# An fp32 feature-crossing matmul on one core: VectorE's drains stand three units behind instead of two

## The chip, the cores and the metric

The kernel runs on one core of one Trainium2 chip. The metric is the device time of one execution in microseconds; three executions of the kernel before gave 876.68, 878.67 and 880.71, with a median of 878.67 us. One further execution was profiled, and all rows here are of that one.

## The reference

`x` is 512 x 64. All products of two columns and of three columns of `x` are appended to it (64 + 2016 + 41664 = 43744 features), and the result is multiplied by `W` (43744 x 512); a layer norm and a relu follow. In fp32:

```
pw = x[:, pairs[:, 0]] * x[:, pairs[:, 1]]
tp = x[:, trips[:, 0]] * x[:, trips[:, 1]] * x[:, trips[:, 2]]
feats = concatenate([x, pw, tp], axis=1)
h = feats @ W + b
hn = (h - mean(h)) * rsqrt(var(h) + 1e-5) * gamma + beta
y = relu(hn)
```

## The kernel before, in words

**What is multiplied.** The triples that begin with column i are x[:, i] times a tail of the list of pairs. So W's rows of one i (a group) are multiplied by tiles of 128 pair products, which all groups share, the result stands in PSUM, and x[:, i] comes in only when it is read out: `drain` (L929 to L937) does acc = psum * scale + acc for 128 x 512 elements of one PSUM bank, one VectorE instruction (L934), with column i of `x` as the scale. Two large groups may be taken together (`joined_pair`, L277), with fewer block products P1 to P7 and sums and differences of blocks of W in their place (`add`, L924). Rows that fit in neither way are packed into 36 tiles at the end.

**Units.** All work on W is a list of 328 units, `UNITS`. A unit is one tile for 4 banks (in groups) or one or two chunks for 2 banks (in pairs); with two chunks, or as a tile, it is 12 TensorE matmuls, with one chunk 6. fp32 values are split into two halves, so each product is three matmuls (L1020 to L1022: hi by hi, hi by lo, lo by hi). For each unit ScalarE copies W to `w_hi` (L833), VectorE subtracts to `w_lo` (L907, `split_lo`), and TensorE multiplies. `w_hi` and `w_lo` are a ring of 8 places of 512 columns: a unit of two chunks takes two of them, so ScalarE's copy of such a unit waits until TensorE has done the unit some four before (`ring_free`).

**Stages.** The head is units 0 to 34: 15 groups, whose last units are 1, 3, 5, 7, 9, 12, 15, 19, 22, 24, 26, 27, 28, 31 and 34; the groups of 27 and of 28 are one unit each. Their banks alternate, 4 to 7 and 0 to 3. Units 35 to 267 are 13 joined pairs and one plain group between them (unit 105). The first pair (35 to 44) has two chunks, the others three to six. Units 268 to 327 are the packed tiles with three more pairs of two chunks.

**VectorE's order** is written out by hand (L948 on): for each unit u first the products due there (`multiply`, L879), the sums of a chunk (`sums_of`, L889 to L894), the low halves of feature tiles (`build_lo`, L900), then `split_lo(u)`, then the differences of W that unit u+2 needs (`add`), and then all drains whose unit plus lead is at most u. A drain waits for TensorE to finish its unit (`w_used`). Everything behind it on VectorE waits with it. TensorE waits for `lo_ready` of each unit, and, where a unit opens a bank or adds to one that was just read, for the drains of that bank (`bank_free`, counted in `drained`). The work ahead of `split_lo(u)` at the end of the head is: for unit 26 the sums for chunk 4; for 27 a product; for 28 a product and the low half of K5; for 29 the low half of S4; for 30 the sums for chunk 5; for 33 the low half of S5.

**The other queues.** ScalarE's `load_head` (L796) loads W for the head's groups when `split_lo` of the group four before is done; its order is by units too. SyncE's `gather` (L677) fetches factors for `multiply` four products ahead, waiting for VectorE's products, and loads W for the pairs when the places were split.

Of the kernel before, what the change touches and what calls it, by code (L numbers as in the profile page):

```python
# [41 lines left out]
def tiles_of(i):  # L42
    return PT if i < 0 else n_pairs(i) // P
# [76 lines left out]
BANK = {"P1": 0, "P6": 0, "P7": 0, "P5": 2, "P3": 2, "P2": 4, "P4": 6}  # L120
SOURCE = {"P1": "B11", "P5": "B12", "P2": "B21", "P6": "B12", "P3": "B22", "P7": "B11", "P4": "B12"}
OPENS = ("P1", "P5", "P2")
ONE = D
# [69 lines left out]
def chunks_of(q):  # L193
    return min(CHUNKS, *(tiles_of(g) // 2 for g in JOINED[q]))
# [25 lines left out]
def add_load(kind, slots, **what):  # L220
    KIND_COUNT[kind] = KIND_COUNT.get(kind, 0) + 1
    LOADS.append(Load(kind, len(UNITS), tuple(slots), count=KIND_COUNT[kind],
                      after_lo=max(_slot_lo[s] for s in slots), after_t=max(_slot_t[s] for s in slots), **what))
    return len(LOADS) - 1


def add_unit(what, load, raw, width, **more):
    at = _ring_at[0]
    if at + width > RING:
        at = 0  # L230
    users = [u for u in _ring_user[at:at + width] if u is not None]
    unit = Unit(what, load, raw, width, ring=at, ring_free=max(users, default=-1) + 1, **more)
    unit.bank_free = tuple(_bank_drain[b] if unit.opens else 0 for b in unit.banks)
    for s in range(at, at + width):
        _ring_user[s] = len(UNITS)
    _ring_at[0] = (at + width) % RING
    UNITS.append(unit)
    return len(UNITS) - 1


def add_drain(unit, bank, m, column, lead=2):
    DRAINS.append(Drain(unit, bank, m, column, lead))
    _bank_drain[bank] = len(DRAINS)


def widths(n):
    return [(k, min(2, n - k)) for k in range(0, n, 2)]


def plain_group(number, i, lo, hi, slots, first):  # L250

    n = hi - lo + 1
    load = add_load(f"G{number % 4}", slots, group=i, e=hi, n=n)
    banks = tuple(range(first, first + BT))

    order = list(range(n)) if lo > 1 else list(range(n - 1, -1, -1))
    for k in order:
        u = add_unit("tile", load, slots[k], 1, tiles=(hi - k,), banks=banks, opens=k == order[0])
    for s in slots:
        _slot_lo[s] = u + 1  # L260
    for m in range(BT):
        add_drain(u, first + m, m, ONE if i < 0 else i)


_regions = {"B11": 0, "B12": CHUNKS, "B21": 2 * CHUNKS, "B22": 3 * CHUNKS}
for _n, (_i, _lo, _hi) in enumerate(HEAD):
    _s0 = CHUNKS * (_n % 4)

    plain_group(_n, _i, _lo, _hi, list(range(_s0, _s0 + _hi - _lo + 1)), 4 * ((_n + len(HEAD)) % 2))
    if _n == ALONE_GROUPS - 1:  # L270
        ALONE_END = len(UNITS)
# [5 lines left out]
def joined_pair(_q):  # L277
    global _regions, _t_count
    _i, _k = JOINED[_q]
    _c = chunks_of(_q)  # L280
    _extra = min(tiles_of(_i), CAP) - 2 * _c
    SUM[_q] = D + 1 + _q
    PAIR_FIRST.append(len(UNITS))
    _shift = 3 if _c == 2 else 0
    if 0 < _q < BIG and chunks_of(_q - 1) > 2:
        _regions = {"B11": _regions["B22"], "B12": _regions["B21"], "B21": _regions["B11"], "B22": _regions["B12"]}
    _at = {kind: base + _shift for kind, base in _regions.items()} if _q < BIG else LATE_AT
    _load = {}
    for _kind, _g in (("B11", _i), ("B12", _k), ("B21", _i), ("B22", _k)):
        _load[_kind] = add_load(_kind, range(_at[_kind], _at[_kind] + _c), group=_g, chunks=_c)  # L290
    _places = [CHUNKS * (n + 1) - 1 for n in range(_extra)] if _q < BIG else LATE_EXTRA[:_extra]
    if _extra:
        _load["E"] = add_load("E", _places, group=_i, e=2 * _c + _extra, n=_extra)
    _last = {}
    _split = {}
    for _what in ("P1", "P5", "P2", "P6", "P3", "P7", "E", "P4"):
        if _what == "E":
            for _n in range(_extra):
                _u = add_unit("tile", _load["E"], _places[_extra - 1 - _n], 1, tiles=(2 * _c + 1 + _n,),
                              banks=(4, 5, 6, 7), opens=False)  # L300
                if _n == 0:
                    UNITS[_u].bank_free = (0, 0, *_bank_drain[6:8])
                _last["E"] = _u
            continue
        for _at0, _w in widths(_c):
            _raw = _at[SOURCE[_what]] + _at0
            _u = add_unit(_what, _load[SOURCE[_what]], _raw, _w, chunk=_c - _at0,
                          banks=(BANK[_what], BANK[_what] + 1),
                          opens=_at0 == 0 and (_what in OPENS or (_what == "P4" and not _extra)))
            _split[_what, _at0] = _u  # L310
            if _what in ("P6", "P7", "P3") and _at0 == 0:
                UNITS[_u].bank_free = tuple(_bank_drain[b] for b in UNITS[_u].banks)
            _last[_what] = _u
        if _q == BIG - 1:
            LAST_PAIR[_what] = len(UNITS)

        for _of, _done, _half, _col in (("P1", "P1", 0, _i), ("P5", "P5", 1, _k), ("P6", "P6", 0, _k),
                                        ("P3", "P3", 0, _k), ("P7", "P7", 1, SUM[_q])):
            if _done == _what:
                for _m in range(2):  # L320
                    add_drain(_last[_of], BANK[_of] + _m, 2 * _half + _m, ONE if _col < 0 else _col)
        if _what == ("P7" if _extra else "P2") and not _extra:
            for _m in range(2):
                add_drain(_last["P2"], 4 + _m, _m, ONE if _i < 0 else _i)
    if _extra:
        for _m in range(2):
            add_drain(_last["E"], 4 + _m, _m, ONE if _i < 0 else _i)
    for _m in range(2):
        add_drain(_last["P4"], 6 + _m, 2 + _m, ONE if _i < 0 else _i)

    for _what, _of, _to, _other, _lo in (("T1", "P5", "B12", "B11", None), ("T2", "P6", "B12", "B22", "P5"),
                                         ("T3", "P7", "B11", "B12", "P1"), ("T4", "P4", "B12", "B21", "P6")):
        for _at0, _w in widths(_c):
            _add = Add(_what, _q, _at[_to] + _at0, _at[_other] + _at0, _w, unit=_split[_of, _at0])
            _add.lo = 0 if _lo is None else _split[_lo, _at0] + 1
            _add.loads = {"T1": (_load["B11"], _load["B12"]), "T2": (_load["B22"],), "T3": (),
                          "T4": (_load["B21"],)}[_what]

            if _what in ("T3", "T4"):
                _add.after = UNITS[_split["P6" if _what == "T3" else "P7", _at0]].t  # L340
            _t_count += 1
            UNITS[_split[_of, _at0]].t = _t_count
            ADDS.append(_add)
    for _kind, _of in (("B11", "P7"), ("B12", "P4"), ("B22", "P3")):
        for _s in range(_at[_kind], _at[_kind] + _c):
            _slot_lo[_s] = _last[_of] + 1
    for _s in range(_at["B21"], _at["B21"] + _c):
        _slot_lo[_s], _slot_t[_s] = _last["P2"] + 1, _t_count
    for _s in _places:
        _slot_lo[_s] = _last["E"] + 1  # L350


for _q in range(BIG):
    joined_pair(_q)
    if _q in BETWEEN:
        _g, _lo, _hi = BETWEEN[_q]
        plain_group(len(HEAD) + _q, _g, _lo, _hi, [RAW - 1], 4)
# [7 lines left out]
for _n in range(PACKS):  # L365
    _s = _n % RINGS
    _stretch, _within = divmod(_n, STRETCH)
    _bank = FINAL_BANK if _stretch == len(JOINED) - BIG else BT
    PACK_UNIT[_n] = len(UNITS)
    _load0 = add_load(f"K{_n % 8}", [_s], pack=_n)  # L370
    _u = add_unit("pack", _load0, _s, 1, pack=_n, banks=tuple(range(_bank, _bank + BT)), opens=_within == 0)
    _slot_lo[_s] = _u + 1
    if _within == STRETCH - 1 and _bank != FINAL_BANK:
        for _m in range(BT):
            add_drain(_u, _bank + _m, _m, ONE, 3)
        joined_pair(BIG + _stretch)
# [741 lines left out]
```

## Time and profile before

| | |
|---|---|
| median of three executions | 878.67 us |
| profiled execution | 876.86 us |
| its span, first to last instruction | 874.8 us |
| TensorE matmuls busy | 858.7 us (98%) |
| VectorE busy | 752.5 us (86%) |
| ScalarE busy | 323.0 us (37%) |
| data moved | 141.40 MB, mean 162 GB/s |

The profiled execution's own time lies 2.06 us over its span, and 1.81 us below the median. Matmuls overlap: a row lasts 0.39 us, while the next starts 0.22 to 0.23 us after it, and the ends are modelled. So an idle time given for TensorE leaves out 0.16 us of what was lost.

### The profile page before, as it was taken

How to read it: one execution, taken by the hardware profiler on the slowest of the kernel's cores; microseconds unless marked ns; L12 is line 12 of the kernel's file. 1: busy time of each engine (PE TensorE's matmuls, PEld its weight loads, DVE VectorE, ACT ScalarE, POOL GpSimd, SP SyncE). 2: the span in 40 equal slices, each digit the busy share in tenths (PEclk: the TensorE clock that was granted, in tenths of full speed). 3: DMA queues.
4: the chain of work that ended last, by engine and by line, in shares of the span. 5: the costliest groups of instructions: out<-in, count | busy, mean ns of one | idle time of the engine just before them, and what ended most of it. 6: DMA issues, size and time to landing. Idle time of an engine off the chain costs nothing.

```text
span 874.8 us, 10621 instructions
## 1 busy us (share of the span) xinstructions
PE 858.7 (98%) x3742; PEld 704.5 (81%) x3742; DVE 752.5 (86%) x923; ACT 323.0 (37%) x376; POOL 5.6 (1%) x23
## 2 busy tenths in 40 slices
PE   9999899999999999999999999999999999999996
PEld 6778687878888788888888888888888888787885
DVE  5998998999898989889988898898988958687796
ACT  3433234334343334333333333333344524242431
POOL 2000000000000000000000000000000000000000
PEclk9999999999999999999999999999999999999999
DMA  9969311414364565653919439174281362818501
GB/s 266 284 206 312 90 73 36 157 48 157 115 196 155 178 227 174 235 151 125 308 60 320 137 113 320 53 256 131 97 321 47 97 194 67 247 59 265 140 1 48
DMA packets 78141, 141.40 MB, mean 162 GB/s; under 512 B 9321, under 2 KB 9577, under 8 KB 78089
## 3 DMA queue, kind: packets, MB, share of 16 engines
q1 hardware_dynamic: 65833, 117.86, 42.3%
q10 hardware_dynamic: 12256, 22.88, 7.7%
q8 instruction: 29, 0.48, 0.2%
q14 instruction: 23, 0.19, 0.1%
HBM read 126.09 MB, written 14.61 MB: 161 GB/s over the span
## 4 chain that ended last, share of the span: by engine, by line
PE 85%; DVE 10%; issue 3%; DMA 1%; ACT 0%; DVEq 0%; ACTq 0%
PE psum L1020 28%; PE psum L1022 28%; PE psum L1021 28%; DVE acc L934 5%; DVE w_lo L907 3%; DVE a_lo L900 1%; DVE w_raw L924 1%; DMA w_raw<-w 1%; PE psum L1040 1%; DVE prod L879 0%; PE psum L1045 0%; ACT w_hi L833 0%; DVE sums L892 0%; DVE sums L890 0%; DVE sums L889 0%
## 5 line engine op out<-in xcount | busy, mean ns | idle before, releaser
L1020 PE MATMUL psum<-w_hi,a_hi 128*128 128x512 f32 x1234 | 481.7, 390 | 7.0 <-DVE w_lo L907 4.1
L1021 PE MATMUL psum<-w_lo,a_hi 128*128 128x512 f32 x1234 | 480.2, 389 | 0.0
L1022 PE MATMUL psum<-w_hi,a_lo 128*128 128x512 f32 x1234 | 480.2, 389 | 0.0
L833 ACT CAST w_hi<-w_raw 128x1024 fp32r<-128x1024 f32 (+1 forms) x328 | 286.0, 890 | 486.2 <-DVE w_raw L924 208.4
L907 DVE TENSOR_TENSOR w_lo<-w_raw,w_hi 128x1024 fp32r<-128x1024 f32 (+1 forms) x328 | 328.4, 1018 | 38.8 <-ACT w_hi L833 37.5
L1020 PEld LDWEIGHTS psum<-w_hi,a_hi 128*128 128x128 f32 x1234 | 231.6, 188 | 61.0 <-DVE w_lo L907 9.6
L1022 PEld LDWEIGHTS psum<-w_hi,a_lo 128*128 128x128 f32 x1234 | 231.6, 188 | 48.3
L1021 PEld LDWEIGHTS psum<-w_lo,a_hi 128*128 128x128 f32 x1234 | 231.7, 188 | 47.4
L934 DVE SCALAR_TENSOR_TENSOR acc<-psum,scale,acc 128x512 f32<-128x512 f32 x296 | 206.9, 747 | 65.7 <-PE psum L1022 65.4
L924 DVE TENSOR_TENSOR w_raw<-w_raw 128x1024 f32<-128x1024 f32 (+1 forms) x136 | 155.4, 1143 | 3.2 <-DMA w_raw<-w 2.8
L879 DVE TENSOR_TENSOR prod<-left,right 128x512 f32<-128x512 f32 (+1 forms) x50 | 34.3, 685 | 0.0
L788 ACT CAST a_hi<-prod 128x1024 fp32r<-128x1024 f32 (+1 forms) x9 | 7.8, 862 | 17.7 <-DVE prod L879 17.6
L788 ACT CAST a_hi<-sums 128x1024 fp32r<-128x1024 f32 x6 | 6.3, 1051 | 21.1 <-DVE sums L894 21.1
L900 DVE TENSOR_TENSOR a_lo<-left,a_hi 128x1024 fp32r<-128x1024 f32 (+2 forms) x11 | 12.3, 1127 | 0.0
L788 ACT CAST a_hi<-left 128x1024 fp32r<-128x1024 f32 (+2 forms) x11 | 10.6, 970 | 0.0
L900 DVE TENSOR_TENSOR a_lo<-right,a_hi 128x1024 fp32r<-128x1024 f32 x8 | 9.8, 1222 | 0.0
L900 DVE TENSOR_TENSOR a_lo<-prod,a_hi 128x1024 fp32r<-128x1024 f32 (+1 forms) x9 | 8.8, 981 | 0.0
L788 ACT CAST a_hi<-right 128x1024 fp32r<-128x1024 f32 x8 | 8.4, 1048 | 0.0
L900 DVE TENSOR_TENSOR a_lo<-sums,a_hi 128x1024 fp32r<-128x1024 f32 x6 | 7.3, 1220 | 0.0
L985 DVE TENSOR_TENSOR acc<-psum,acc 128x512 f32<-128x512 f32 x4 | 2.7, 687 | 4.7 <-PE psum L1022 4.7
L1005 PE MATMUL psum<-w_lo 128*128 128x512 f32 x8 | 3.8, 649 | 1.9 <-DVE w_lo L941 1.9
L840 ACT ACTIVATE small<-small 128x1 f32<-128x1 f32 x4 | 0.8, 204 | 13.0 <-DVE small L988 13.0
(47 smaller groups left out, 70.9 us busy)
## 6 DMA issues: line engine op xcount, KB each, us to landing
w_raw<-w SPq DMA_DIRECT2D x16, 1536.0 KB, 9.4
w_raw<-w SPq DMA_DIRECT2D x12, 1024.0 KB, 6.2
w_raw<-w SPq DMA_DIRECT2D x14, 768.0 KB, 5.0
w_raw<-w SPq DMA_DIRECT2D x8, 1280.0 KB, 7.2
w_raw<-w SPq DMA_DIRECT2D x18, 512.0 KB, 6.9
q_list<-prod ACTq DMA_DIRECT2D x35, 256.0 KB, 3.3
left<-q_list SPq DMA_DIRECT2D x9, 512.0 KB, 9.3
p_list<-prod ACTq DMA_DIRECT2D x16, 256.0 KB, 6.1
```

The lines of the kernel that those rows point to most:

```text
L788: last = nc.scalar.copy(hi, src)
L833: nc.scalar.copy(w_hi[0:rows, unit.ring:unit.ring + unit.width, :], w_raw[0:rows, unit.raw:unit.raw + unit.width, :]).then_inc(hi_ready, 1)
L879: nc.vector.tensor_tensor(prod[0:rows, prod_slot(f), :], left[0:rows, s, :], right[0:rows, s, :], ALU.mult).then_inc(prod_ready, 1)
L900: last = nc.vector.tensor_tensor(lo, src, hi.bitcast(F32), ALU.subtract)
L907: nc.vector.tensor_tensor(w_lo[0:rows, unit.ring:unit.ring + unit.width, :], w_raw[0:rows, unit.raw:unit.raw + unit.width, :], w_hi[0:rows ...
L924: nc.vector.tensor_tensor(to, first, second, ALU.subtract).then_inc(t_ready, 1)
L934: nc.vector.scalar_tensor_tensor(out=acc[:, at.m, :], in0=psum[:, at.bank, :], scalar=scale[:, at.m, at.column:at.column + 1], in1=acc[:, ...
L1005: nc.tensor.matmul(psum[:, SELECT_BANK + 3, :], warm[:, 0:P], warm, start=True, stop=True)
L1020: nc.tensor.matmul(psum[:, bank, :], hi, wh, start=start, stop=False, skip_group_check=True)
L1021: nc.tensor.matmul(psum[:, bank, :], hi, wl, start=False, stop=False, skip_group_check=True)
L1022: return nc.tensor.matmul(psum[:, bank, :], lo, wh, start=False, stop=stop, skip_group_check=True)
L1040: nc.tensor.matmul(psum[:, unit.banks[m], :], columns(hi, m), wk[:, unit.ring, :], start=unit.opens and k == 0, stop=False, skip_group_che ...
```

## The change

The drains of the head's groups (and of the single group, unit 105), and those of the joined pairs with three or more chunks, get a lead of 3 in place of 2. They stand behind `split_lo` of the third unit after their own, with all that stands ahead of that. No instruction is added or taken away, on any engine. The pairs of two chunks keep a lead of 2, and the packed tiles keep the 3 that they had.

```diff
@@ plain_group
     for m in range(BT):
-        add_drain(u, first + m, m, ONE if i < 0 else i)
+        add_drain(u, first + m, m, ONE if i < 0 else i, 3)
@@ joined_pair
+    _lead = 3 if _c > 2 else 2
...
                 for _m in range(2):
-                    add_drain(_last[_of], BANK[_of] + _m, 2 * _half + _m, ONE if _col < 0 else _col)
+                    add_drain(_last[_of], BANK[_of] + _m, 2 * _half + _m, ONE if _col < 0 else _col, _lead)
...
-                add_drain(_last["P2"], 4 + _m, _m, ONE if _i < 0 else _i)
+                add_drain(_last["P2"], 4 + _m, _m, ONE if _i < 0 else _i, _lead)
...
-            add_drain(_last["E"], 4 + _m, _m, ONE if _i < 0 else _i)
+            add_drain(_last["E"], 4 + _m, _m, ONE if _i < 0 else _i, _lead)
...
-        add_drain(_last["P4"], 6 + _m, 2 + _m, ONE if _i < 0 else _i)
+        add_drain(_last["P4"], 6 + _m, 2 + _m, ONE if _i < 0 else _i, _lead)
```

## Rows read from the trace of the kernel before

**Rows 1.** The page: busy time by engine.
```profile
PE 858.7 (98%) x3742; PEld 704.5 (81%) x3742; DVE 752.5 (86%) x923; ACT 323.0 (37%) x376; POOL 5.6 (1%) x23
```

**Rows 2.** Windows: stretch, length, busy time of PE, PEld, DVE, ACT, POOL; granted clock, DMA.
```profile
18.00:106.00 88.00, 83.72 (x363) 67.38 (x363) 81.07 (x130) 28.56 (x43) 0.52 (x1) 1.00 0.75 236
...
141.00:307.00 166.00, 164.77 (x723) 135.12 (x722) 153.89 (x184) 62.80 (x72) 0.00 (x0) 1.00 0.40 133
307.00:725.00 418.00, 418.00 (x1846) 346.12 (x1845) 358.71 (x391) 160.61 (x168) 0.00 (x0) 1.00 0.54 176
725.00:800.00 75.00, 73.55 (x321) 59.46 (x320) 63.23 (x77) 27.94 (x34) 0.00 (x0) 1.00 0.47 147
```

**Rows 3.** Waits: who waited for whom: us in total, times, longest us.
```profile
DVE acc L934 <- PE psum L1022: 65.4, 65, 3.3
...
PE psum L1020 <- DVE w_lo L907: 4.1, 7, 1.3
...
PE psum L1020 <- DVE acc L934: 2.8, 4, 1.4
```

**Rows 4.** Timeline of PE at its waits: start us, us, engine, line, [idle before, releaser].
```profile
38.91 0.39 PE L1022 MATMUL psum<-w_hi,a_lo 128*128 128x512 f32 x1
40.61 0.50 PE L1020 MATMUL psum<-w_hi,a_hi 128*128 128x512 f32 x1 [1.31 <-DVE w_lo L907]
...
46.78 0.50 PE L1020 MATMUL psum<-w_hi,a_hi 128*128 128x512 f32 x1 [0.43 <-DVE w_lo L907]
...
94.92 0.47 PE L1020 MATMUL psum<-w_hi,a_hi 128*128 128x512 f32 x1 [1.39 <-DVE acc L934]
...
98.86 0.50 PE L1020 MATMUL psum<-w_hi,a_hi 128*128 128x512 f32 x1 [0.93 <-DVE w_lo L907]
...
102.10 0.50 PE L1020 MATMUL psum<-w_hi,a_hi 128*128 128x512 f32 x1 [0.22 <-DVE w_lo L907]
...
153.12 0.50 PE L1020 MATMUL psum<-w_hi,a_hi 128*128 128x512 f32 x1 [0.35 <-DVE w_lo L907]
...
185.10 0.50 PE L1020 MATMUL psum<-w_hi,a_hi 128*128 128x512 f32 x1 [0.40 <-DVE w_lo L907]
...
293.33 0.50 PE L1020 MATMUL psum<-w_hi,a_hi 128*128 128x512 f32 x1 [0.47 <-DVE w_lo L907]
```

**Rows 5.** Timeline of DVE in the head, same columns.
```profile
28.46 2.73 DVE L934 SCALAR_TENSOR_TENSOR acc<-psum,scale,acc 128x512 f32<-128x512 f32 x4 [0.94 <-PE psum L1022]
...
34.04 1.22 DVE L900 TENSOR_TENSOR a_lo<-sums,a_hi 128x1024 fp32r<-128x1024 f32 x1
35.18 0.68 DVE L907 TENSOR_TENSOR w_lo<-w_raw,w_hi 128x512 fp32r<-128x512 f32 x1
35.78 2.72 DVE L934 SCALAR_TENSOR_TENSOR acc<-psum,scale,acc 128x512 f32<-128x512 f32 x4
38.41 0.42 DVE L889 TENSOR_TENSOR sums<-prod 128x256 f32<-128x256 f32 x1
...
39.88 0.68 DVE L907 TENSOR_TENSOR w_lo<-w_raw,w_hi 128x512 fp32r<-128x512 f32 x1
40.48 0.69 DVE L879 TENSOR_TENSOR prod<-left,right 128x512 f32<-128x512 f32 x1
...
77.03 1.41 DVE L934 SCALAR_TENSOR_TENSOR acc<-psum,scale,acc 128x512 f32<-128x512 f32 x2 [0.15 <-PE psum L1022]
...
94.02 2.72 DVE L934 SCALAR_TENSOR_TENSOR acc<-psum,scale,acc 128x512 f32<-128x512 f32 x4
```

**Rows 6.** Timeline of ACT and its queue: W's load for units 29 to 31, and its use.
```profile
76.97 0.39 ACTq L804 DMA_DIRECT2D w_raw<-w  x1
...
87.11 1.15 ACT L833 CAST w_hi<-w_raw 128x512 fp32r<-128x512 f32 x2 [2.02 <-DMA w_raw<-w]
```

**Rows 7.** Timeline of DVE ahead of PE's wait at 153.12.
```profile
144.60 1.41 DVE L934 SCALAR_TENSOR_TENSOR acc<-psum,scale,acc 128x512 f32<-128x512 f32 x2 [0.94 <-PE psum L1022]
...
151.85 1.82 DVE L907 TENSOR_TENSOR w_lo<-w_raw,w_hi 128x1024 fp32r<-128x1024 f32 x2
```

## The prediction

> **What bounds the kernel.** I read the page's busy line first: TensorE is busy for 98% of the span [rows 1], and its granted clock is 1.00, so 2.4 GHz, in every window [rows 2]. So a change of VectorE's order can win only time in which TensorE stood still. The table of windows says where that was [rows 2]: in the head (18 to 106) 88.00 - 83.72 = 4.3 us are missing, in 141 to 307 1.2 us, in 725 to 800 1.5 us, and in the 418 us between 307 and 725 nothing. The waits name the causes: TensorE waited for `w_lo` 7 times, 4.1 us, and for drains 4 times, 2.8 us. Against this VectorE waited for TensorE ahead of a drain 65 times, 65.4 us in all [rows 3]. These waits are what the change attacks: while VectorE stands in front of a drain, splits that TensorE needs soon stand behind it.
>
> **What one wait of TensorE costs.** Matmuls start 0.22 to 0.23 us apart. At 40.61 the start before is 38.91, so 1.70 - 0.23 = 1.47 us are lost where the row says 1.31; the first matmul after a wait lasts 0.50 and not 0.39, and the next start is that 0.11 later too [rows 4]. I take each bracket plus 0.27. So the eight waits of rows 4 cost 1.58, 0.70, 1.66, 1.20, 0.49, 0.62, 0.67 and 0.74. Two smaller ones have no bracket and show only as wider distances of starts: about 0.2 ahead of unit 28 and 0.26 ahead of unit 112.
>
> **Part 1, the head up to unit 27.** Tiles take TensorE 2.72 us a unit, 12 starts of 0.227. VectorE's steps, by the distance between starts: product or split 0.60 (39.88 to 40.48), low half of a tile 1.14 (34.04 to 35.18), four sums 1.47 (38.41 to 39.88), four drains 2.63 (35.78 to 38.41) [rows 5]. Before, VectorE idled 0.94 ahead of unit 5's drains at 28.46, and unit 7's drains stood ahead of the sums and of `split_lo(10)`, which then came at 39.88, too late: the wait at 40.61 [rows 4, 5]. After: the head's start is fixed by the first matmuls, `split_lo(7)` ends near 27; then product, low half, `split_lo(8)` (2.34) to 29.4; unit 5's drains, by then finished on TensorE, to 32.0; product, low half, `split_lo(9)` to 34.4; sums and `split_lo(10)` (2.07) to 36.5. TensorE wants it at 38.91 + 0.23 = 39.1. Unit 7's drains to 39.1, product and `split_lo(11)` to 40.3 (wanted 41.9), product, the low half of one tile (half the size, so as a product), `split_lo(12)` to 42.1 (wanted 44.6). Both waits, at 40.61 and 46.78, go: 1.58 + 0.70 = 2.27 us. From there VectorE waits at drains for TensorE and is well ahead.
>
> **Part 2, units 28 and 29, where the change adds a wait.** These are groups of one unit, so a bank is opened again two units after its group ended: unit 28 needs unit 26's drains, unit 29 unit 27's. Unit 26's drains now stand behind the low half of S4 and `split_lo(29)`, unit 27's behind the sums for chunk 5 and `split_lo(30)`. Unit 22's drains were bound by TensorE at 77.03 [rows 5], so they come at 77.03 - 2.27 = 74.76. From there VectorE is never idle: drains 2.63, sums 1.47, split 0.60, product and split with the short wait for `w_hi` behind ScalarE's S4 copy 1.7: 81.15. Unit 24's drains 2.63, product, low half, split 2.34, then S4's low half and split 1.74: unit 26's drains start at 87.86. Before, the opener started 94.92 - 94.02 = 0.90 after its drains began [rows 4, 5], so unit 28 starts at 88.76; TensorE would be free for it 18 units after unit 10, at 39.14 + 18 * 2.72 = 88.1: 0.6 lost. Unit 27's drains start at 87.86 + 2.63 + 1.47 + 0.60 = 92.56, unit 29 at 93.46, where it could have started at 88.76 + 2.72 = 91.48: 1.98 lost. With 0.11 each for the restarts 2.8 us are lost here. Splits 30 and 31 are then ready in time. Before, the waits from unit 28 to the one at 102.10 cost 0.2 + 1.66 + 1.20 + 0.49 = 3.55, so this part gives 0.8, and not 3.5. Head together: 2.27 + 0.8 = 3.1 us; I take 3.2, the distance of the starts of unit 32: 93.46 + 3 * 2.72 + 0.11 = 101.7 in this walk, against 102.10 + 2.72 + 0.11 = 104.9.
>
> **Part 3, pairs of three chunks.** Four waits, all for `w_lo`, cost 0.62 + 0.67 + 0.74 + 0.26 = 2.3 us. The first, walked: VectorE idled 0.94 ahead of unit 46's drains at 144.60, and split 51 began at 151.85 behind two more [rows 7]. After, low half and `split_lo(49)` fill the idle time, and unit 48's drains (1.32) stand behind `split_lo(51)`: it is done at about 150.6, and TensorE wants it at 152.6. The same holds at 185.10 (1.32 us of drains leave its path, 0.67 was missing). At 293.33 the four drains of unit 105 (2.63) now stand behind `split_lo(108)`, 0.74 was missing. All four go. The nearest openers here are unit 105, in whose third bank TensorE arrives 1.36 us after unit 104, and the first P7 unit three units after P6's last (4.1 us): two drains of 0.70 fit in both. Bound: 0 (a drain that is late takes back what the split wins) to 2.3; I take 2.3, as every split gains at least 1.3.
>
> **Part 4, nothing.** In the pairs of four to six chunks, TensorE lost nothing between 307 and 725 [rows 2]; 65.4 us of VectorE's waits mostly move from the drain to the split that waits for `w_hi`, whose ring place TensorE frees. The cover is that each split is ready before TensorE comes; without it each late one would cost its lateness. The late pairs (1.5 us) keep their leads. No DMA is reordered; loads and gathers wait for splits and products, which come earlier or at the same distance from TensorE.
>
> **Sum.** 3.2 + 2.3 = 5.5 us, 876.86 - 5.5 = 871.4 for the profiled execution. That is 0.63%, and on the median 878.67 it gives 873.2.
>
> **Rules weighed.** The windows show that the missing time is on TensorE. The Trainium skill, "Perfetto Trace Analysis", section "Optimization Strategy", says to find the gaps on the most-contended engine and make what they wait for start sooner. By that rule alone all gaps, 10.4 us (7.7 in rows 4, 0.5 in the small ones, 2.3 in the late pairs, by the window 1.5 and 0.27 for each of three waits), are to be won. Against it stands another: the row at 94.92 shows TensorE waiting for a drain of its bank. "PSUM — Partial Sum Buffer", section "PSUM bank collisions raise a hardware error", in the Trainium skill, says the hardware neither arbitrates nor stalls when two engines meet in a bank, so the opener has to be held back by a semaphore. By that rule part 2's loss can't be skipped, and the trace agrees, with 1.39 us of idle time [rows 4].
>
> **Rivals.**
> (a) The one-unit groups eat the head's gain: the walk of part 2 is 3 us too kind. For it: VectorE is busy there without a gap from 79 to 105. Then only the pairs and a remainder count, 2 to 3.5 us: 875.9.
> (b) The pairs give nothing, since VectorE's waits merely move to `w_hi`: 3.2 us, 875.5. Against: the three-chunk pairs show VectorE late by its own work.
> (c) VectorE is further ahead than I think and units 28 and 29 don't wait: 5.5 + 2.8 = 8.3 us, 870.4. Against: unit 22's drains are tied to TensorE.
> (d) Slower: a drain now hangs behind a split whose W is late. W for units 29 to 31 was asked for at 76.97 and used at 87.11, 10.1 us later, with ScalarE idle 2.02 for it [rows 6]; unit 26's drains now stand behind `split_lo(29)`. If it landed after 87.2, each us costs one: to lose 4.4 us beyond the gain of 5.5 it must land at 97 or later, giving 883. Against: the load is issued when `split_lo(24)` is done, which comes near 72.8 in place of 76.9, and so would land at 83.
> (e) The change does nothing measurable, 878.7: this would need new waits of 5.5 us.
>
> **Chances.** Forecast 0.56; (a) 0.17, (b) 0.12, (c) 0.08, (d) 0.03, (e) 0.04. A measurement of this kernel can tell about 0.5% (4.4 us) from no change. Faster by more holds (c) and most of the forecast, 0.60; within it (a), (b), (e) and the forecast's lower edge, 0.37; slower 0.03. The range takes in (a), (b) and (c), and about 1 us for the spread of medians: 869.5 to 878.
>
> **What would show it.** TensorE without a wait from 17 to 88; two waits of about 0.5 and 1.8 us by drains at 88.8 and 93.5; no wait between 141 and 307; the window 725 to 800 unchanged, 5.5 us earlier; VectorE's total wait for TensorE ahead of drains well below 65.4, with waits for `w_hi` in its place. It is wrong if new waits for drains appear in pairs, or at unit 28 longer than 2 us.

## The result, and the profile after

The kernel after takes 872.03 us (median of 6 executions, 870.97 to 872.94), the kernel before 878.05 (6 executions, the three named at the start among them, 875.51 to 880.71): a ratio of 0.9936, with a 95% interval of 0.9924 to 0.9949. A ratio here is an estimate from all executions and not the quotient of the two medians (which is 0.9931); where a gain in us stands beside a ratio below, it is worked out from the ratio, and can lie up to 0.5 us off the difference of the medians. One of the 21 further executions of the kernel before that stand beside e1 to e4 took 1450.77 us, at a mean granted clock of 0.557, and enters no ratio. The prediction was 873.2, a ratio of 0.9937, with a range of 869.5 to 878. The profiled execution took 872.2 us, with a span of 870.4. The lines of kernel.py behind L293 have numbers higher by two than before: the first matmul of a product is L1022, the drain L936, the split L909, the low half of a feature tile L902.

Busy time on the page of the kernel after, beside [rows 1]: TensorE's busy time is 3.3 us less, and nothing else has changed by over 1 us. The instructions are the same, and 2.2 of the 3.3 us are missing before 12 us, where nothing of the change has run yet (see the section on the hardware), so this line does not measure the gain.

```profile
PE 855.4 (98%) x3742; PEld 704.7 (81%) x3742; DVE 753.4 (87%) x923; ACT 323.7 (37%) x376; POOL 6.1 (1%) x23
```

The windows of the kernel after (columns as in [rows 2]; the last is five microseconds earlier than there):

```profile
18.00:106.00 88.00, 85.80 (x378) 70.47 (x377) 83.63 (x133) 29.64 (x44) 0.52 (x1) 1.00 0.78 243
...
141.00:307.00 166.00, 166.00 (x735) 137.43 (x734) 156.44 (x188) 63.16 (x72) 0.00 (x0) 1.00 0.44 141
307.00:725.00 418.00, 418.00 (x1846) 346.12 (x1845) 359.21 (x390) 162.03 (x168) 0.00 (x0) 1.00 0.53 173
720.00:795.00 75.00, 73.56 (x321) 59.40 (x320) 62.71 (x77) 28.30 (x35) 0.00 (x0) 1.00 0.46 145
```

Of the 4.3 us that were missing in the head 2.2 are left, of the 1.2 in 141 to 307 nothing, and the late window misses 1.44 where it missed 1.45. The middle one was full and is full.

The waits of the kernel after, beside [rows 3]:

```profile
DVE w_lo L909 <- ACT w_hi L835: 72.1, 63, 6.1
...
DVE acc L936 <- PE psum L1024: 28.3, 34, 3.6
...
PE psum L1022 <- DVE acc L936: 3.6, 5, 1.7
```

In the kernel before, VectorE's wait for ScalarE's copy was:

```profile
DVE w_lo L907 <- ACT w_hi L833: 37.5, 20, 6.0
```

VectorE's waits ahead of drains fell from 65.4 us to 28.3, and its waits for ScalarE's copy rose from 37.5 to 72.1; the line of TensorE waiting for `w_lo`, 4.1 us before, is gone. What TensorE still waits for are drains, 3.6 us in 5 waits. Here are the start of its steady stream and three of them; the others are 0.19 us at 745.44 and 0.62 at 793.73:

```profile
18.67 0.39 PE L1022 MATMUL psum<-w_hi,a_hi 128*128 128x512 f32 x1
...
90.03 0.47 PE L1022 MATMUL psum<-w_hi,a_hi 128*128 128x512 f32 x1 [0.48 <-DVE acc L936]
...
94.73 0.47 PE L1022 MATMUL psum<-w_hi,a_hi 128*128 128x512 f32 x1 [1.72 <-DVE acc L936]
...
783.34 0.47 PE L1022 MATMUL psum<-w_hi,a_hi 128*128 128x512 f32 x1 [0.64 <-DVE acc L936]
```

In this profiled execution TensorE's steady stream (the matmuls of L1022 to L1024, from unit 2 on) began at 18.67, in that of the kernel before at 17.38. So 1.29 is to be taken off these starts to compare them with the prediction's walk: the two waits in the head stand at 88.74 and 93.44 on its clock, where it had 88.76 and 93.46. VectorE's timeline in the head of the kernel after, for [rows 5]:

```profile
30.36 2.72 DVE L936 SCALAR_TENSOR_TENSOR acc<-psum,scale,acc 128x512 f32<-128x512 f32 x4
...
36.80 0.68 DVE L909 TENSOR_TENSOR w_lo<-w_raw,w_hi 128x512 fp32r<-128x512 f32 x1
37.40 2.72 DVE L936 SCALAR_TENSOR_TENSOR acc<-psum,scale,acc 128x512 f32<-128x512 f32 x4
...
81.82 0.69 DVE L909 TENSOR_TENSOR w_lo<-w_raw,w_hi 128x512 fp32r<-128x512 f32 x1 [0.44 <-ACT w_hi L835]
...
89.14 2.72 DVE L936 SCALAR_TENSOR_TENSOR acc<-psum,scale,acc 128x512 f32<-128x512 f32 x4
...
93.24 0.68 DVE L909 TENSOR_TENSOR w_lo<-w_raw,w_hi 128x512 fp32r<-128x512 f32 x1
93.84 2.72 DVE L936 SCALAR_TENSOR_TENSOR acc<-psum,scale,acc 128x512 f32<-128x512 f32 x4
```

Unit 5's drains at 30.36 wait for nothing now. Split 10 begins at 36.80, ahead of unit 7's drains and no longer behind them; less 1.29 that is 35.5, against 39.88 before. Unit 26's drains at 89.14 and unit 27's at 93.84 are 87.85 and 92.55 on the old clock. Each opener of TensorE (the first matmul into a bank that is opened again) comes 0.89 after the start of its drains. On ScalarE the load of W for units 29 to 31 ([rows 6]) is now issued earlier, and used 9.5 us later:

```profile
74.18 0.39 ACTq L806 DMA_DIRECT2D w_raw<-w  x1
...
83.68 1.14 ACT L835 CAST w_hi<-w_raw 128x512 fp32r<-128x512 f32 x2 [1.36 <-DMA w_raw<-w]
```

And on VectorE ahead of unit 51 ([rows 7]) the split (the wide one here) no longer stands behind unit 48's drains:

```profile
147.53 1.22 DVE L909 TENSOR_TENSOR w_lo<-w_raw,w_hi 128x1024 fp32r<-128x1024 f32 x1
148.67 1.41 DVE L936 SCALAR_TENSOR_TENSOR acc<-psum,scale,acc 128x512 f32<-128x512 f32 x2
```

Between profiles the gain is 876.86 - 872.2 = 4.7 us, and 1.3 more are hidden by the later beginning. By medians it is 6.0 us, by the ratio 5.6.

### The profile page after: what moved, and what is told of

Its sections match the earlier page's. It is cut to its first block, busy times and chain, and to the rows that moved or that the text cites. A ratio compares the mean times of both kernels' runs of the same rounds, so it can differ in the third digit from the quotient of the medians.

```text
span 870.4 us, 10621 instructions
## 1 busy us (share of the span) xinstructions
PE 855.4 (98%) x3742; PEld 704.7 (81%) x3742; DVE 753.4 (87%) x923; ACT 323.7 (37%) x376; POOL 6.1 (1%) x23
## 4 chain that ended last, share of the span: by engine, by line
PE 90%; DVE 6%; issue 2%; DMA 1%; ACT 0%; ACTq 0%; DVEq 0%
PE psum L1022 30%; PE psum L1024 30%; PE psum L1023 30%; DVE acc L936 3%; DVE w_lo L909 1%; DMA w_raw<-w 1%; PE psum L1042 1%; DVE a_lo L902 1%; DVE w_raw L926 0%; PE psum L1047 0%; ACT w_hi L835 0%; ACT prod L846 0%; DVE stats L988 0%; DVE acc L987 0%; DVE sums L894 0%
## 5 line engine op out<-in xcount | busy, mean ns | idle before, releaser
L1022 PE MATMUL psum<-w_hi,a_hi 128*128 128x512 f32 x1234 | 480.7, 390 | 3.6 <-DVE acc L936 3.6
L1024 PE MATMUL psum<-w_hi,a_lo 128*128 128x512 f32 x1234 | 480.1, 389 | 0.0
L909 DVE TENSOR_TENSOR w_lo<-w_raw,w_hi 128x1024 fp32r<-128x1024 f32 (+1 forms) x328 | 330.5, 1018 | 72.7 <-ACT w_hi L835 72.1
L1022 PEld LDWEIGHTS psum<-w_hi,a_hi 128*128 128x128 f32 x1234 | 231.6, 188 | 54.5 <-DVE w_lo L909 3.3
L1024 PEld LDWEIGHTS psum<-w_hi,a_lo 128*128 128x128 f32 x1234 | 231.6, 188 | 48.2
L936 DVE SCALAR_TENSOR_TENSOR acc<-psum,scale,acc 128x512 f32<-128x512 f32 x296 | 206.6, 746 | 28.7 <-PE psum L1024 28.3
L902 DVE TENSOR_TENSOR a_lo<-left,a_hi 128x1024 fp32r<-128x1024 f32 (+2 forms) x11 | 12.3, 1123 | 0.0
L902 DVE TENSOR_TENSOR a_lo<-right,a_hi 128x1024 fp32r<-128x1024 f32 x8 | 9.7, 1218 | 0.0
L902 DVE TENSOR_TENSOR a_lo<-prod,a_hi 128x1024 fp32r<-128x1024 f32 (+1 forms) x9 | 8.8, 981 | 0.0
L902 DVE TENSOR_TENSOR a_lo<-sums,a_hi 128x1024 fp32r<-128x1024 f32 x6 | 7.3, 1222 | 0.0
## 6 DMA issues: line engine op xcount, KB each, us to landing
w_raw<-w SPq DMA_DIRECT2D x16, 1536.0 KB, 10.4
```

The lines of the kernel that those rows point to most:

```text
L902: last = nc.vector.tensor_tensor(lo, src, hi.bitcast(F32), ALU.subtract)
L909: nc.vector.tensor_tensor(w_lo[0:rows, unit.ring:unit.ring + unit.width, :], w_raw[0:rows, unit.raw:unit.raw + unit.width, :], w_hi[0:rows ...
L936: nc.vector.scalar_tensor_tensor(out=acc[:, at.m, :], in0=psum[:, at.bank, :], scalar=scale[:, at.m, at.column:at.column + 1], in1=acc[:, ...
L1022: nc.tensor.matmul(psum[:, bank, :], hi, wh, start=start, stop=False, skip_group_check=True)
L1024: return nc.tensor.matmul(psum[:, bank, :], lo, wh, start=False, stop=stop, skip_group_check=True)
```

## The experiments

**Head and pairs apart.** The theory was the prediction's: the groups' drains (head and unit 105) give 3.9 us, the pairs' 1.55. Rival (b) had the pairs give nothing. `e1_head_only` keeps the lead of 3 in the groups alone:

```diff
-    _lead = 3 if _c > 2 else 2
+    _lead = 2
```

> Lead 3 in the groups alone (the head's 15 and the one of unit 105), lead 2 in all pairs. My theory is that the gain sits in a few named waits of TensorE. The head then gives its 3.1 us, and the wait ahead of unit 108 goes too (0.74 us), because what stood ahead of it were the four drains of unit 105, a group: 3.9 us faster than the kernel before, about 874.2. TensorE's waits ahead of units 51 and 66 (0.6 to 0.7 us each) stay, and the small one ahead of unit 112. The rival that the gain comes from VectorE waiting less in all pairs would give 1 us or less here.

Measured: 873.44 us against 877.35, ratio 0.9959 [0.9945 to 0.9972], so 3.6 us (3.9 by the medians). Its waits on TensorE up to unit 112:

```profile
88.31 0.47 PE L1022 MATMUL psum<-w_hi,a_hi 128*128 128x512 f32 x1 [0.48 <-DVE acc L936]
...
93.01 0.47 PE L1022 MATMUL psum<-w_hi,a_hi 128*128 128x512 f32 x1 [1.73 <-DVE acc L936]
...
149.43 0.50 PE L1022 MATMUL psum<-w_hi,a_hi 128*128 128x512 f32 x1 [0.38 <-DVE w_lo L909]
...
181.41 0.50 PE L1022 MATMUL psum<-w_hi,a_hi 128*128 128x512 f32 x1 [0.40 <-DVE w_lo L909]
...
297.88 0.50 PE L1022 MATMUL psum<-w_hi,a_hi 128*128 128x512 f32 x1 [0.56 <-DVE w_lo L909]
```

The head's two drain waits are those of the kernel after. The waits ahead of units 51 and 66 stay, that ahead of 108 is gone, and that ahead of 112 (297.88) costs 0.72 by starts and 0.83 with its restart, where 0.26 was expected. A likely reading is that with 108's wait gone TensorE comes earlier, while VectorE's pair drains still stand in front. So 0.57 us of the win at 108 came back four units later, 3.9 - 0.57 = 3.3; the times, 3.6 and 3.9, are too coarse to confirm it.

`e2_pairs_only` does the other half:

```diff
-        add_drain(u, first + m, m, ONE if i < 0 else i, 3)
+        add_drain(u, first + m, m, ONE if i < 0 else i)
```

> Lead 3 in the pairs of three chunks and more, lead 2 in the groups. By my theory the waits ahead of units 51, 66 and 112 go (0.62 + 0.67 + 0.26 = 1.55 us), the one ahead of unit 108 stays, and the head is as before: 876.5. By the rival (VectorE's shorter waits in all pairs carry the gain) 4 us or more are gained, 874 or less.

Measured: 875.78 us, ratio 0.9984 [0.9975 to 0.9992], 1.4 us. Its waits ahead of units 51, 66 and 112 are gone, that ahead of 108 stays (the 0.47 missing in the window below). The product of the two ratios is 0.9943, and both edits together gave 0.9936: the parts add up within the intervals, and the interval of e2 leaves out 1, against rival (b).

`e3_three_chunks_only` goes on from e2 and keeps the lead of 3 in pairs of exactly three chunks:

```diff
-    _lead = 3 if _c > 2 else 2
+    _lead = 3 if _c == 3 else 2
```

> Lead 3 in the three pairs of three chunks alone. By my theory the pairs of four to six chunks give nothing, so this equals the version with all pairs, 876.5, although VectorE's wait ahead of drains stays some 25 us higher. By the rival it falls back to 878.

Measured: 875.33 us, ratio 0.9983 [0.9972 to 0.9994], the same as e2. Window and waits of e2:

```profile
141.00:307.00 166.00, 165.53 (x731) 136.78 (x729) 155.68 (x186) 62.89 (x73) 0.00 (x0) 1.00 0.44 137
```

```profile
DVE acc L936 <- PE psum L1024: 32.4, 36, 3.8
```

and of e3:

```profile
141.00:307.00 166.00, 165.53 (x731) 136.74 (x730) 155.48 (x186) 62.86 (x73) 0.00 (x0) 1.00 0.42 137
```

```profile
DVE acc L936 <- PE psum L1024: 59.3, 59, 3.3
```

This is the clearest pair of rows of the study. The pairs of four to six chunks moved 27 us of VectorE's waits (59.3 to 32.4) from one place to another, and the time did not change: TensorE had lost nothing there. All that the pairs give comes from the three-chunk ones, where TensorE stood still.

**The price at units 28 and 29.** The prediction had a lead of 3 cost 2.8 us there, in place of 3.55. `e4_one_unit_groups_back` gives the drains of units 26 and 27 their old place:

```diff
-        add_drain(u, first + m, m, ONE if i < 0 else i, 3)
+        add_drain(u, first + m, m, ONE if i < 0 else i, 2 if u in (26, 27) else 3)
```

> The changed kernel, but the drains of units 26 and 27 at lead 2 again. By my walk TensorE then starts unit 28 without a wait, waits 0.6 us at unit 29 for unit 27's drains and 1.1 us at unit 30 for its split, which stands behind the sums for chunk 5: 1.9 us lost with the restarts in place of 2.7, so 0.8 us faster than the changed kernel, 871.2. If the longer lead is not what makes these two waits, the time is that of the changed kernel, 872.0.

Measured: 871.0 us, ratio 0.9924 [0.9912 to 0.9937]; that is 1.0 us less than the kernel after by the ratio, with intervals that overlap. Its two waits in the head:

```profile
92.35 0.47 PE L1022 MATMUL psum<-w_hi,a_hi 128*128 128x512 f32 x1 [0.39 <-DVE acc L936]
...
96.30 0.50 PE L1022 MATMUL psum<-w_hi,a_hi 128*128 128x512 f32 x1 [0.96 <-DVE w_lo L909]
```

By starts they lost 0.55 and 1.12, expected 0.6 and 1.1; with the restarts 1.86, against 2.68 in the kernel after. So by the traces the lead of 3 is a small loss, 0.8 us, for groups of one unit with the work that stands there; the times alone don't settle it. The head's gain comes from the longer groups ahead of them.

**What makes VectorE late there.** If the drains of units 26 and 27 are late because VectorE is overfull with feature tiles, then moving tiles that nobody needs yet should take both waits away. `e5_s4_s5_later` moves the low halves of S4 and S5 and the sums for chunk 5 behind them:

```diff
-            ("K", 3): 22, ("S", 3): 24, ("K", 4): 25, ("K", 5): 28, ("S", 4): 29,
-            ("S", 5): 33, ("K", 6): PAIR_FIRST[1] + 4, ("S", 6): PAIR_FIRST[2] + 6}
+            ("K", 3): 22, ("S", 3): 24, ("K", 4): 25, ("K", 5): 28, ("S", 4): 32,
+            ("S", 5): 45, ("K", 6): PAIR_FIRST[1] + 4, ("S", 6): PAIR_FIRST[2] + 6}
...
-SUMS_AT = {5: 1, 10: 2, 20: 3, 26: 4, 30: 5, PAIR_FIRST[1] + 8: 6}
+SUMS_AT = {5: 1, 10: 2, 20: 3, 26: 4, 42: 5, PAIR_FIRST[1] + 8: 6}
```

> The changed kernel, with three pieces of feature work moved out from in front of the drains of units 26 and 27: the low half of S4 goes from unit 29 to unit 32, the sums for chunk 5 from unit 30 to unit 42, the low half of S5 from unit 33 to unit 45, where VectorE idled 2.4 us (all are needed much later). If the two waits at units 28 and 29 come only from the work between a unit and its drains, they go: unit 26's drains start 1.1 us earlier and are in time, unit 27's 2.6 us earlier, 0.1 us late at most. 2.6 us faster than the changed kernel, 869.4. If VectorE as a whole is too slow there, the waits come back at units 30 to 39 and the time is about 871 to 872.

Measured: 868.8 us against 876.94, ratio 0.9911 [0.9897 to 0.9924], level with e10 below as the fastest version of the study. Against the kernel after it gains 2.2 us by the ratios (3.2 by the medians, of two sets of executions); expected were 2.6. Both waits are gone. What TensorE waited for up to 752, beside 0.20 at 740.75, is:

```profile
46.49 0.50 PE L1022 MATMUL psum<-w_hi,a_hi 128*128 128x512 f32 x1 [0.31 <-DVE w_lo L909]
...
751.85 0.50 PE L1022 MATMUL psum<-w_hi,a_hi 128*128 128x512 f32 x1 [1.25 <-DVE w_lo L909]
```

The wait at 46.49 is ahead of unit 13, and has nothing to do with the move: VectorE's order there is that of the kernel after, which had no wait. But TensorE's stream began 2.57 us earlier in this execution (at 16.10), VectorE's work there ran only 1.67 us earlier, and TensorE came 0.47 us before `split_lo(13)` was done. VectorE's order ahead of units 28 and 29 in e5:

```profile
84.30 1.29 DVE L909 TENSOR_TENSOR w_lo<-w_raw,w_hi 128x512 fp32r<-128x512 f32 x2
85.50 2.72 DVE L936 SCALAR_TENSOR_TENSOR acc<-psum,scale,acc 128x512 f32<-128x512 f32 x4
...
88.74 2.72 DVE L936 SCALAR_TENSOR_TENSOR acc<-psum,scale,acc 128x512 f32<-128x512 f32 x4
```

Splits 28 and 29 now follow each other (84.30, two instructions), and unit 27's drains start 3.24 after unit 26's (4.70 before the move), so both are in time. The price came from the 1.14 of S4's low half and the 1.47 of the sums, which the drains now had ahead of them, and from some 0.5 us more: in the kernel after, the split at 81.82 waited 0.44 us, as ScalarE copied S4 ahead of `w_hi`, and with S4 moved it does not wait. The three pieces were moved together; that S5's low half plays no part in these two waits is read from the order, where it stands behind both drains.

`e8_s4_s5_later_lead_2` makes the same move in the kernel before, to see whether it needs the lead at all:

> The kernel before, all leads as they were, with only the three pieces of work moved as in the version with lead 3. Of the 3.5 us lost between units 28 and 31 about 2.5 come back (unit 29 still waits 0.7, unit 31 0.2); the waits at 40.6 and 46.8 and those of the pairs stay. 2.5 us faster than the kernel before. Together with lead 3 the two edits then don't add up: 5.5 + 2.5 would be 8, and 8.1 is what the version with both gives, by removing the losses that lead 3 itself made.

Measured: 873.98 us, ratio 0.9968 [0.9956 to 0.998], 2.8 us; expected 2.5. Of the waits between units 28 and 31 one of 0.25 is left (94.37), where 0.7 was expected. Alone the move gives 2.8 us, the lead alone 5.6 (0.64%), both 7.8 (0.89%): a little less than the sum of 8.4, as is to be expected when both edits attack units 28 to 31, though the intervals don't tell 7.8 from 8.4. Its waits at 41.20 [1.32] and 47.36 [0.39] are those of the kernel before, at 40.61 and 46.78 [rows 4]: these only the lead takes away.

**More of the same.** If three units are better than two, are four better? `e6_lead_4`:

```diff
-        add_drain(u, first + m, m, ONE if i < 0 else i, 3)
+        add_drain(u, first + m, m, ONE if i < 0 else i, 4)
...
-    _lead = 3 if _c > 2 else 2
+    _lead = 4 if _c > 2 else 2
```

> Lead 4 in place of 3, in the same places. By my walk the head's two waits shrink (unit 26's drains no longer stand behind a wait of VectorE, 0.8 and 0.5 us lost), about 0.6 us is lost anew at unit 10, and unit 105 waits 1.7 us in its third bank for unit 104's drains, which now stand behind the product and the split of unit 108. In all 872 to 873.5, so no better than lead 3. The rival that a longer lead is always better, as VectorE waits less, gives 870 or less.

Measured: 878.69 us, ratio 1.0023 [1.0014 to 1.0032]. This is slower than the kernel before, and the expectation missed by over 5 us. The profiled execution was the fastest of the eleven, 877.07, so its waits account for that time and not for the 1.6 us by which the median is longer; five of the eleven had a mean granted clock of 0.991 to 0.993, against 0.997 in the profiled one, and what lies behind that is open. The two longest waits on TensorE in e6:

```profile
96.70 0.47 PE L1022 MATMUL psum<-w_hi,a_hi 128*128 128x512 f32 x1 [3.13 <-DVE acc L936]
...
120.31 0.47 PE L1022 MATMUL psum<-w_hi,a_hi 128*128 128x512 f32 x1 [1.57 <-DVE acc L936]
```

The first one opens unit 29, which needs unit 27's drains. ScalarE and VectorE of e6 ahead of it:

```profile
93.61 1.04 ACT L790 CAST a_hi<-sums 128x1024 fp32r<-128x1024 f32 x1 [9.69 <-PE psum L1024]
94.56 3.12 ACT L835 CAST w_hi<-w_raw 128x512 fp32r<-128x512 f32 x5
```

```profile
95.20 0.69 DVE L909 TENSOR_TENSOR w_lo<-w_raw,w_hi 128x512 fp32r<-128x512 f32 x1 [2.78 <-ACT w_hi L835]
95.81 2.72 DVE L936 SCALAR_TENSOR_TENSOR acc<-psum,scale,acc 128x512 f32<-128x512 f32 x4
```

Unit 27's drains now stand behind split 31. Split 31 needs ScalarE's copy, and that stood behind S5's copy, which may overwrite its place only when TensorE has done unit 28 (`ALONE_END`); ScalarE stood idle 9.69 us until then. So TensorE waits for drains, these for a copy, and this for TensorE's own unit just before: with a lead of 4 a loop of waits is closed, and nothing in it is overlapped. The second wait, at 120.31, is the same loop by the ring's places: unit 34's drains stand behind split 38, and ScalarE's copy for it waited 4.38 us for TensorE to free two places. My expectation had looked at VectorE's load only, and not at what ScalarE waits for; the long wait that it had at unit 105 did not come.

`e9_lead_4_s5_later` is e6 with e5's move, which takes S5's copy out of the way:

> Lead 4 with the low half of S4, the sums for chunk 5 and the low half of S5 moved away as before (units 32, 42, 45). The version with lead 4 was slower than the kernel before, and TensorE's longest wait, 3.1 us at 96.7, was for unit 27's drains. Its trace suggests why: they stand behind the split of unit 31, whose w_hi stands on ScalarE behind the copy of S5, and that copy waits until TensorE has done unit 28. If that is so, moving S5 takes this wait away, and the one ahead of unit 28 (0.7 us) too, as less work stands before unit 26's drains: 4.2 us faster than lead 4 alone, 0.9975 of the kernel before. The waits at 23, 41, 120 and 163 (0.9, 1.0, 1.7, 0.7 us with their restarts) stay. If instead lead 4 is too long for groups of one unit as such, the wait stays above 2 us.

Measured: 874.01 us against 876.8, ratio 0.997 [0.9959 to 0.9982]; expected 0.9975. The wait ahead of unit 29 is gone, the one by the ring's places stays (116.59, [1.57]), as expected of the two causes. A new one came near the start:

```profile
23.38 0.47 PE L1022 MATMUL psum<-w_hi,a_hi 128*128 128x512 f32 x1 [2.91 <-DVE acc L936]
```

```profile
19.81 0.69 DVE L881 TENSOR_TENSOR prod<-left,right 128x512 f32<-128x512 f32 x1 [3.97 <-DMA right<-x_t]
...
22.49 2.72 DVE L936 SCALAR_TENSOR_TENSOR acc<-psum,scale,w_raw 128x512 f32<-128x512 f32 x4
```

Unit 1's drains stand behind a product whose factors had not landed. This is rival (d)'s mechanism, a drain behind an instruction that waits for a DMA, at another place than I had named and only at a lead of 4. In e6 the same product waited 3.78 us, and the opener 0.69, at 23.21: it goes on at the same time, but in e9 TensorE's steady stream had begun at 14.87 and not at 16.93, so it arrived earlier and waited longer. The wait at 41 (0.71 in e6), which was expected to stay, is gone: TensorE had by then lost the 2.91 us and ran at the lower clock for some 3 us more (below). So the time agrees with the expectation, but in part by luck, as two of its steps went otherwise.

**The two-chunk pairs.** The change keeps them at 2. `e7_all_pairs` gives all pairs a lead of 3:

```diff
-    _lead = 3 if _c > 2 else 2
+    _lead = 3
```

> Lead 3 also in the four pairs of two chunks. There P7 adds to P6's bank two units after P6. The first pair has slack and loses nothing. In the three late pairs the drains move behind another split, and at times a difference or a low half (0.6 to 2.3 us), while TensorE already waits for them there: each costs 1 to 2 us, 875 in all. The rival, that leads of 2 there are too short as well, gives 871 or less.

Measured: 874.56 us, ratio 0.9975 [0.9966 to 0.9984], so 3.4 us slower than the kernel after by the ratio. In each of the three late pairs TensorE waits for drains where it did not, or waits longer; two of the rows, the third is at 832.90 and as long:

```profile
735.72 0.47 PE L1022 MATMUL psum<-w_hi,a_hi 128*128 128x512 f32 x1 [1.15 <-DVE acc L936]
...
784.29 0.47 PE L1022 MATMUL psum<-w_hi,a_hi 128*128 128x512 f32 x1 [1.16 <-DVE acc L936]
```

With two chunks each product is one unit, so a bank is wanted again within few units, and the third unit is too late. This last step is read from the order of units; no run separates it.

**The late pairs' own order.** `e10_late_drains_first` goes on from e5, and in the late units lets VectorE drain before the differences of W:

```diff
                 split_lo(u)
...
+                if PAIR_FIRST[BIG] <= u:
+                    while done < len(DRAINS) and DRAINS[done].unit + DRAINS[done].lead <= u:
+                        drain(done)
+                        done += 1
                 while own and max(ADDS[own[0]].unit - ADD_LEAD, ADDS[own[0]].lo - 1) <= u:
```

> The version with S4 and S5 moved and lead 3, and from unit 277 on VectorE does the drains that are due ahead of the differences of W, not behind them. TensorE waits 0.6 us for P6's drains in one of the late pairs, and these stand behind one difference (1.13 us), so that wait goes: 0.9 us with its restart. The wait ahead of the next packed tile (0.6 us) stands behind a low half, not a difference, and stays. 868.2 on the scale on which the version without it had 869.0; between 0 and 1 us faster is what the clock times can barely tell, so the trace decides. If the difference delayed makes its own split late, the wait turns up one or two units later.

Measured: 869.21 us, ratio 0.9914 [0.99 to 0.9928], no different from e5's 0.9911. The wait of 0.64 that e5 had at 779.98 is gone, and the next one, 0.61 there, took it over, where the expectation had it stay as it was:

```profile
791.95 0.50 PE L1026 MATMUL psum<-w_hi,a_hi 128*128 128x512 f32 x1 [1.22 <-DVE acc L936]
```

VectorE has no idle time from 775 to 792 there, so the order only decides at which opener it is late.

## Why the prediction was right, and where it missed

**What bounds the kernel**: it held. What was won was time in which TensorE stood still, and e3 against e2 shows the converse: 27 us of VectorE's waits moved with no effect that the times can tell (0.9984 and 0.9983).

**Part 1** (2.27 us, waits at 40.61 and 46.78 go): both are gone. The walk had unit 5's drains from 29.4 to 32.0; they ran from 29.1 to 31.7 on its clock. One sentence of this part was wrong: that VectorE is well ahead from unit 12 on. Its own steps, carried on, give unit 9's drains to 44.7 and then 0.60, 1.14 and 0.60 for what stands ahead of unit 13, so 47.1, where TensorE wants it at 47.3. In the kernel after, `split_lo(13)` was in time by about 0.5 us, in an execution whose TensorE stream began late; in e5, with an early one, TensorE lost 0.47 us there. That part 1 gave all its 2.27 us in this profile is to that extent luck.

**Part 2** (2.8 us lost at units 28 and 29, in place of 3.55): the starts were right to 0.02 us. By starts 0.64 and 1.88 were lost, and 0.08 at each restart: 2.68. The head together, from the steady stream's beginning to the start of unit 32, took 84.3 us (102.99 - 18.67) against 87.6 (104.96 - 17.38): 3.3 us, where 3.2 was said. The rule of the Trainium skill, "Perfetto Trace Analysis", section "Optimization Strategy", to find what blocks the saturated engine and make it start sooner, named the right places: by it alone 10.4 us were to be won, the change gave 5.6 and e5 7.8, where the S4 work that blocked was moved and both waits went. But e6 made the blocked splits sooner still and lost 2 us against the kernel before, because the drains became what TensorE waited for. In the kernel after, the opener waits 1.72 us, until the drains of its bank; this agrees with the Trainium skill, "PSUM — Partial Sum Buffer", section "PSUM bank collisions raise a hardware error", by which a bank has to be guarded by a semaphore.

**Part 3** (2.3 us in the three-chunk pairs and at unit 108): all four waits went, and the window 141 to 307 is full. Over the whole trace 5.7 us went (4.4 of the span and 1.29 of the later beginning), and 5.7 - 3.3 leaves 2.4. The split of unit 51 ends at 148.67 in a trace in which TensorE runs 3.3 - 1.29 = 2.0 us ahead of the old one, so at 150.7 on the old clock; 150.6 was said. What the walk left out shows in e1 alone: the gap at 112 grows when 108's goes. In the whole change it goes too.

**Part 4** (nothing): e2 and e3 show it, and the late window misses the same 1.4 us. VectorE's waits moved from the drains (37.1 us less) to ScalarE's copies (34.6 us more), as said.

**Rivals.** (a) and (b) fell with e1 and e2. (c) fell: units 28 and 29 do wait. (e) fell: the interval leaves out 1. (d) did not come: the load of W was issued at 74.18, 72.9 on the old clock (72.8 was said), and its user waited 1.36 us, with no drain late by it. Its mechanism was real only with a lead of 4. The expectations of the experiments missed four times: the 0.57 us at unit 112 in e1, e6 as a whole, the waits at 23 and 41 in e9, and the wait in e10 that grew from 0.61 to 1.22.

**Open.** The wait ahead of unit 289 (751.85 in e5) differs between profiles of kernels that are the same there: no bracket and at most 0.2 us lost in the kernels before and after, 0.87 in e3, 1.25 in e5, 1.56 in e10. W of a packed tile lands late, as ScalarE's row in e5 shows (10.44 and 10.37 in the kernels before and after):

```profile
750.45 0.62 ACT L835 CAST w_hi<-w_raw 128x512 fp32r<-128x512 f32 x1 [11.44 <-DMA w_raw<-w]
```

Why the transfer is late in some executions was not tried. It accounts for up to 1.7 us of differences between single profiles, by starts; how often it comes in the executions without a profile, and so what part it has in the ratios, no trace shows.

## What to carry to other kernels

Where engines take their work in a fixed order, a long wait of the engine that is not the bottleneck is only worth moving if the bottleneck itself stood still behind it: price the change by the idle rows of the bottleneck. Moving a read-out back by one unit helps up to the point where the next opener of its bank comes, so count that distance for each kind of group, the shortest above all, and walk the order by starts. And ask of each instruction that the read-out now stands behind what *it* waits for: if that is the bottleneck's own last unit, a loop closes, and the same edit one step further can lose all that it won, as here (0.9936 with a lead of 3, 1.0023 with 4).

## What was not expected of the hardware

**An idle stretch and the clock.** In e9 TensorE had run without a gap from 14.87 to 20.3, was then idle 2.91 us ahead of 23.38, and the granted clock fell behind it. Windows of e9:

```profile
20.00:24.00 4.00, 1.09 (x6) 0.58 (x5) 3.97 (x9) 3.42 (x5) 0.00 (x0) 0.99 1.07 287
24.00:28.00 4.00, 4.00 (x12) 3.12 (x11) 4.00 (x7) 0.85 (x2) 0.00 (x0) 0.58 1.06 326
28.00:32.00 4.00, 4.00 (x19) 3.30 (x18) 4.00 (x7) 1.14 (x2) 0.00 (x0) 1.00 1.07 273
```

From 24 to 28 the clock was 0.58, so mostly 1.2 GHz, and 12 records stand where 19 stand in the next window; matmuls started 0.43 us apart, not 0.227. That is about 1.6 us lost beside the wait itself. In e6 an idle stretch of 3.13 us, longer, was not followed by a fall:

```profile
97.00:101.00 4.00, 4.00 (x19) 3.29 (x18) 4.00 (x7) 0.68 (x1) 0.00 (x0) 1.00 0.66 196
```

So the length of one idle stretch alone does not say whether the clock falls.

**The beginning.** TensorE's steady stream began anywhere between 14.87 us (e9) and 18.67 (the kernel after) in the twelve profiles, though nothing that the kernels do up to there differs. Most of the distance is TensorE's clock. From 12 to 16 us in the kernel after and in e9:

```profile
12.00:16.00 4.00, 4.00 (x10) 3.11 (x10) 3.86 (x7) 1.52 (x3) 3.67 (x8) 0.50 1.06 313
```

```profile
12.00:16.00 4.00, 4.00 (x20) 3.30 (x18) 2.89 (x5) 1.76 (x3) 3.96 (x14) 1.00 1.06 331
```

The kernel after was granted 0.50 there, 1.2 GHz, and e9 the full 2.4 GHz: 10 records against 20. From the first matmul of a feature tile to the steady stream it took 8.29 us (10.38 to 18.67) in the one and 5.55 (9.32 to 14.87) in the other. That is 2.7 of the 3.8 us; the other 1.1 are the later first matmul, whose cause is open. So two profiles of nearly the same program can differ by 3.8 us before any of the change has run, and starts were compared only after the beginning was taken off. Not all that comes later shifts with it, as the wait ahead of unit 13 in e5 shows.
